# Sharing the PSUM evictions of the second-norm transposes between ScalarE and VectorE

### What is the reference?

```
x = x + 0.5 * ffn(layernorm(x))
x = x + attn(layernorm(x))
x = x + 0.5 * ffn(layernorm(x))

ffn(x):  xd, wd = x and weight, rounded to an fp6 grid in blocks of 32 with a scale each
         return xd @ wd.T + bias
attn(X): q, k, v = X @ Wq, X @ Wk, X @ Wv            # 8 heads of 128
         scores = q @ k.T / sqrt(128) * decay         # causal, no softmax
         ret = scores @ v, normalized over each head's 128 columns
         return (silu(X @ W_G) * ret) @ W_O
```

### What does the change do?

`transpose_1024` gets a flag `alt`. With it, the blocks with an even number are still copied out by ScalarE and those with an odd number by VectorE, and a transpose waits for the copy of the engine that used its PSUM tile last. Only the stage above sets the flag. The transposes of both ffn stages stay as they were, and so do those of the heads, which are written out separately.

```diff
-        def transpose_1024(src_bf, dst_fn):
+        def transpose_1024(src_bf, dst_fn, alt=False):
             t0 = c.cnt["t"]
             s0 = c.cnt["s"]
+            v0 = c.cnt["v"]
             for kc in range(KC):
                 pt = pt0 if kc % 2 == 0 else pt1
-                c.wait("tensor", "s", s0 + kc - 1)
+                if not alt:
+                    c.wait("tensor", "s", s0 + kc - 1)
+                elif kc % 2 == 0:
+                    c.wait("tensor", "s", s0 + kc // 2)
+                else:
+                    c.wait("tensor", "v", v0 + (kc - 1) // 2)
                 c.op("tensor", "transpose", pt[:],
                      src_bf[:, kc * 128:(kc + 1) * 128], id_sb).inc("t")
-                c.wait("scalar", "t", t0 + kc + 1)
-                c.op("scalar", "copy", dst_fn(kc), pt[:]).inc("s")
+                if alt and kc % 2 == 1:
+                    c.wait("vector", "t", t0 + kc + 1)
+                    c.op("vector", "tensor_copy", dst_fn(kc), pt[:]).inc("v")
+                else:
+                    c.wait("scalar", "t", t0 + kc + 1)
+                    c.op("scalar", "copy", dst_fn(kc), pt[:]).inc("s")
             return c.cnt["s"]
...
             c.wait("tensor", "v")
             transpose_1024(t2row_sb[rc % 2],
-                           lambda kc, rr=rc: tt_sb[:, kc, rr * 128:(rr + 1) * 128])
+                           lambda kc, rr=rc: tt_sb[:, kc, rr * 128:(rr + 1) * 128],
+                           alt=True)
```

### What did one profiled run look like?

One profiled execution on the slowest core, in us unless ns is written; L12 is line 12 of the kernel. 1 busy time (PEld: TensorE's weight loads), 2 busy tenths in 40 slices (PEclk: granted clock), 3 DMA queues, 4 the chain that ended last, 5 costly groups with the idle time before them and its releaser, 6 DMA issues.

```text
span 1807.6 us, 15281 instructions; the slowest of 8 cores (1801.5 to 1807.6 us)
## 1 busy us (share of the span) xinstructions
PE 831.7 (46%) x3904; PEld 355.9 (20%) x3904; DVE 990.7 (55%) x1289; ACT 539.0 (30%) x1414; POOL 29.7 (2%) x53
## 2 busy tenths in 40 slices
PE   0001144445432475949585444554419304544455
PEld 0000011111111132424243222332214101111111
DVE  2998878888831233320115455455433168888884
ACT  0445222222147400003234444444410642222220
POOL 0000000000000100000000000000001000000000
PEclk9999966666665587979896777776669756666665
DMA  7100100000001444440200000000033200000000
GB/s 234 35 23 0 47 0 0 0 1 0 0 0 70 174 171 144 163 140 1 70 1 1 1 1 1 1 1 1 1 117 117 93 0 24 23 24 35 23 24 35
DMA packets 19043, 81.27 MB, mean 45 GB/s; under 512 B 2192, under 2 KB 2192, under 8 KB 16656
## 3 DMA queue, kind: packets, MB, share of 16 engines
q1 hardware_dynamic: 11904, 53.02, 8.7%
q0 software_dynamic: 7056, 27.27, 4.0%
HBM read 61.41 MB, written 18.87 MB: 44 GB/s over the span
## 4 chain that ended last, share of the span: by engine, by line
PE 42%; DVE 26%; ACT 13%; issue 11%; DMA 6%; SPq 1%; DVEq 1%; ACTq 0%; POOL 0%; POOLq 0%
PE psc L60 34%; DVE arena L60 26%; ACT arena L60 12%; PE pt L60 4%; PE pbig L60 4%; DMA arena<-wo 1%; DMA arena<-wf 1%; DMA arena<-wq 1%; DMA arena<-wk 1%; DMA arena<-wv 1%; SPq L60 1%; DMA arena<-wg 1%; DVEq L68 1%; ACTq L68 0%; ACT L60 0%
## 5 line engine op out<-in xcount | busy, mean ns | idle before, releaser
L60 PE MATMUL psc<-arena 128*128 128x512 bf16 (+1 forms) x2240 | 651.0, 445 | 134.8 <-DVE arena L60 114.9
L60 PE MATMUL pt<-arena 128*128 128x128 bf16 x576 | 136.8, 264 | 831.7 <-ACT arena L60 581.5
L60 PEld LDWEIGHTS psc<-arena 128*128 128x128 bf16 (+1 forms) x2240 | 227.8, 107 | 493.5 <-issue 336.3
L60 DVE TENSOR_SCALAR arena<-arena 128x1024 f32<-128x1024 f32 (+4 forms) x348 | 169.3, 506 | 204.9 <-ACT arena L60 152.2
L60 DVE TENSOR_TENSOR arena<-arena 128x1024 f32<-128x1024 f32 (+2 forms) x220 | 249.5, 1134 | 24.5 <-DVE arena L60 2.1
L60 DVE SCALAR_TENSOR_TENSOR arena<-arena 128x1024 f32<-128x1024 f32 (+3 forms) x211 | 240.4, 1139 | 29.4 <-ACT arena L60 7.9
L60 PEld LDWEIGHTS pt<-arena 128*128 128x128 bf16 x576 | 59.8, 104 | 919.1 <-issue 906.1
L60 ACT ACTIVATE arena<-arena 128x1024 f32<-128x1024 f32 (+2 forms) x187 | 184.2, 986 | 145.5 <-DVE arena L60 136.4
L60 ACT CAST arena<-arena 128x1024 int32<-128x1024 f32 x40 | 41.8, 1045 | 504.4 <-DVE arena L60 504.4
L60 ACT COPY arena<-pt 128x128 bf16<-128x128 bf16 x576 | 137.7, 265 | 179.4 <-PE pt L60 175.9
L60 ACT CAST arena<-psc 128x512 bf16<-128x512 f32 (+1 forms) x224 | 105.9, 496 | 286.0 <-PE psc L60 244.0
(11 more groups left out here) (14 smaller groups left out, 114.3 us busy)
## 6 DMA issues: line engine op xcount, KB each, us to landing
arena<-x SPq DMA_DIRECT2D x4, 2048.0 KB, 21.2
xspill<-arena POOLq DMA_DIRECT2D x16, 512.0 KB, 2.9
arena<-qsc SPq DMA_DIRECT2D x8, 1024.0 KB, 4.8
arena<-ksc SPq DMA_DIRECT2D x8, 1024.0 KB, 4.9
arena<-xspill POOLq DMA_DIRECT2D x16, 512.0 KB, 4.5
out<-arena POOLq DMA_DIRECT2D x16, 512.0 KB, 3.1
arena<-wf SPq DMA_DIRECT2D x8, 512.0 KB, 3.9
arena<-wq SPq DMA_DIRECT2D x8, 512.0 KB, 4.4
```

Of the source, the lines that this page charges most:

```text
L60: inst = getattr(getattr(self.nc, eng), name)(*a, **k)
```

### What were the times without the change?

| what | value |
|---|---|
| time, median of 3 runs | 1809.03 us (1808.89 to 1882.08) |
| the profiled execution's own time | 1809.1 us |
| its span on the slowest core | 1807.6 us (cores 1801.5 to 1807.6) |
| busy share: PE, DVE, ACT | 46%, 55%, 30% |
| copies out of the transposes' PSUM tiles, whole kernel | x576 on ACT, 137.7 us busy, 265 ns each |
| the transposing stage, 570 to 619 us: PE, DVE, ACT busy | 30.91, 12.10, 30.65 us of 49.00 |
| VectorE's row instructions in this stage | 0.81 us each, one every 3.07 us as a rule |
| the first weight cast behind the fence | starts at 624.37 us |
| the first projection matmul behind it | starts at 642.77 us |

### Did it help?

The edit cost 0.85% of the run time.

The kernel became slower by about 0.85%: 1825.1 us (median of 9 runs) against 1809.0 us (median of 10), a ratio of 1.0085 with a 95% interval of 1.0074 to 1.0097, or 13.4 to 17.5 us more.

A forecast was written before the change was run, and what follows sets the result against it. The prediction took the stage to be bound by a PSUM tile's round trip, not an engine. Row boundaries (17 to 18 us) and odd trips (0 to 4) summed to +17 to +22 us: 1828 us, range 1820 to 1835.

The forecast's parts named there:

- main term: Between row tiles, VectorE's row instruction comes behind that row's four copies: 1.1 to 1.2 us at 15 boundaries, 17 to 18 us.
- round trip of a PSUM tile: In the transpose stage, write, copy out, write again sets 0.77 us per pair; moving the odd copies can't shorten it.
- the strongest way to the other side: Pairs follow each other by 0.43 us, not 0.77: 64 pairs give back 22 us, less 17 at boundaries, about 1804 us.
- the open time at a row boundary: From a row's last pair to the next row's first transpose: 1.88 to 1.99 us, where 0.77 stood before.
- The odd tile's trip: Within rows, VectorE's copy and handover take up to 0.1 us more than ScalarE's: 0 to 4 us over 48 pairs.
- Nothing is saved elsewhere: Outside the odd trip and the row boundaries, the change was put to save nothing.

### Why was the prediction right?

The prediction was 1828 us, within 1820 to 1835; measured were 1825.1 us. Its direction and its mechanism were right, and its main term was too large by 3 to 4 us. Its sum, 17 to 22 us, gives 1826 to 1831 us, and the measured time lies just below that. That the forecast is only 3 us off is in part luck: on the profiled core 1.4 us in the stage and at its end, and 2.1 us behind the projections' first matmul, which it had not put in, stand against the main term's excess.

**The main cause: VectorE's row instruction came onto the path.** The stage transposes 16 row tiles, and each needs an instruction of 0.81 us on VectorE before its transposes can start. Before the change, VectorE did it a row ahead, under the transposes. After the change VectorE first has the present row's four copies to make, in program order, and the last of them must wait for the eighth transpose. So the next row instruction and its handover lie open at every one of the 15 row boundaries: the gap from a row's last pair of transposes to the next row's first grew from 0.77 to 1.69 us, and 15 x 0.92 us are 13.8 of the 15.3 us by which the stage and its end grew on the profiled core; the kernel as a whole lost about 15.4 us by the ratio. Putting the row instruction and its store ahead of the copies again, with all of VectorE's 64 copies kept, gave 1809.1 us, a ratio of 1.0007 (0.9997 to 1.0017): the loss is gone but for the 0.6 us by which the stage stayed longer. The other way round, keeping all copies on ScalarE and only letting the row instruction wait for the last copy of the row before gave 1828.8 us, a ratio of 1.0111 (1.0095 to 1.0127): a loss of this kind without one copy on VectorE. That VectorE's queue is strict FIFO is also what the Trainium skill says in "PSUM — Partial Sum Buffer", section "Engine vs sequencer instructions"; the trace after agrees: the row instruction starts 0.15 us behind the start of the last copy (585.54 and 585.69) in 14 of the 15 rows, and never ahead of it, though the transposes that it waits for were done a row earlier.

**Moving the copies brought nothing, as forecast.** The prediction read the stage as bound by the round trip of a PSUM tile: transpose, copy out, transpose again, 0.77 us for each pair, with two tiles. The even tile's trip stayed on ScalarE, and the pair stayed at 0.77 us after the change. With four PSUM tiles instead of two, all copies on ScalarE, the same 0.77 us carried four transposes, and the kernel took 1788.95 us, a ratio of 0.989 (0.9869 to 0.9912). The engine from which the copies were taken was not the bottleneck: it does all 128 in 25 us when it is given the tiles. This also removes the strongest way to the other side that the prediction named, pairs that follow each other after 0.43 us: on two tiles they never did, in either kernel.

**The term that was mis-sized: the open time at a row boundary.** It was put at 1.1 to 1.2 us, 17 to 18 us in all, and measured 0.92 us, 13.8 us in all. Measured, the steps are 0.13, 0.36, 0.15, 0.81 and 0.24 us, 1.69 in all, against 1.88 to 1.99 put. Three parts were too long. The eighth transpose came 0.13 us behind the seventh, where 0.16 to 0.27 were put. The copy on VectorE was costed at 0.29 us, from an f32 operation on a 128x128 tile in PSUM; the new copy, with 16-bit elements on both sides, took 0.225 us. The row instruction was put 0.06 us behind the copy's end, and in fact it starts 0.15 us behind the copy's start: its record overlaps the end of the copy's. The handover to TensorE was put at 0.2 us and took 0.24, as the chain before had already shown. "VectorE: DVE Perf Modes" in the Trainium skill, section "Side-by-side: where the cycles go for N=2048 bf16", breaks down a much longer operation, of 2048 16-bit elements: in a packed mode with two elements a cycle it takes 1024 cycles at 0.96 GHz, 8 of pipe fill and about 150 of fixed time. Carried over to 128 elements, an estimate is (64 + 8 + 150) / 0.96 = 231 ns, and the trace has 225 ns. With 0.225 us in place of 0.29, the main term would have been 1 us smaller.

**The odd tile's trip was not a term.** The prediction allowed 0 to 4 us for it. VectorE's trip was in fact the shorter one: 0.225 us of copy and 0.14 us to TensorE. With the row instruction ahead again, the transposes into the odd tile were released after 0.74 us (590.00, 590.74, 591.48) where ScalarE's tile took 0.77. That lead is given back once a row, when VectorE's copy comes behind the row instruction (592.22 to 593.07, 0.85 us), and TensorE takes its transposes in order in any case, alternating between the tiles. So the term was 0: within a row, pairs stayed 0.77 us apart.

**One term was missed.** "Nothing is saved elsewhere" was right, but something was lost: the fence behind the stage also waits for the last row's store, which goes with the row instruction and came one row later. The store landed 0.68 us after the last copy, and the stretch from the last row's first transpose to the weight load grew from 3.52 us (616.23 to 619.75) to 4.13 us (631.17 to 635.30), 0.6 us. This was read from the trace and not tried by itself. Together with 0.8 us in four longer rows it makes 13.8 up to the 15.3 us of the profiled core, but for rounding. What made those rows longer stays open; it isn't chance, for they are the same four rows on all eight cores, and the longest has a VectorE copy that starts 0.35 us late, as one does in the kernel with the row instruction ahead.

### What carries over to other kernels?

Before a copy is shared with a second engine, look at what that engine was doing ahead of time: work that it did under the previous step falls behind the new copies in its queue, and has to be issued before them. And when the engine that copies is busy for only part of each period (0.43 of 0.77 us here), look for a round trip of the buffers as the limit. Here a second engine did not shorten it, but two more tiles, which let four transposes share one trip, were worth 19 us.

### What did the runs show of the hardware?

Two ScalarE copies out of PSUM can overlap in the records. Each lasts 0.266 us, but a pair of them takes 0.43 us, so the second starts about 0.16 us after the first. With four tiles ScalarE made 128 of them in about 25 us, 0.19 us each: the lengths of the records add up to 34 us, so their sum is no lower bound. VectorE shows the same, its row instruction starting 0.15 us after the start of a copy of 0.225 us.

The handover from VectorE to TensorE was 0.24 us after the row instruction (128 x 1024) and 0.14 us after a 128 x 128 copy, the same 0.14 us as after ScalarE's copy. What makes the difference was not tried.

TensorE's granted clock was 0.50 of full speed, the level of 1.2 GHz, in this stage in the kernel before and in all four others. TensorE had been idle for 45 us ahead of the stage. In it, its matmul records were busy for 30.9 of 49 us in the kernel before and for 24.5 of 26 us with four tiles.
